# Down products over 192 columns, another order of the first loads and splits, and identity products in TensorE's first waits

## What was changed

The product of the low hidden part in `down` takes 192 columns in place of 256. The combines of VectorE that stood between and behind the score statistics and the score dots move ahead of these. The load of the third piece of the projection weights and that of the first expert move behind the load of the second group's tokens. Splits of the weights are put in another order, and some of them go into the first attention, on ScalarE, VectorE and GpSimd. A new helper `keep_warm(n)` issues n products of the identity with itself into bank 7 of PSUM, where nothing reads them: 10 and 5 around the first transposes of the tokens, and 2 and 5 in each round of the first attention.

```diff
@@ sync: first loads
-            load_piece(2)
-            load_expert(0)
             sp.wait_ge(S["ld_h"], 16 * NT)
             load_x(Group(None, 1))
-            for e in range(1, NE):
+            load_piece(2)
+            for e in range(NE):
                 load_expert(e)
@@ tensor
+            def keep_warm(n):
+                for _ in range(n):
+                    mm(ps[0:128, 7, 0:128], ident[:, :], ident[:, :], start=True, stop=True)
@@ tensor, down
-                    cols = 2 * D if hs is h_hi else 256
+                    cols = 2 * D if hs is h_hi else D
@@ tensor, step
                     if attn and k >= 1:
                         transpose_p(g, 2 * k - 2)
+                    if attn and not ffn and k >= 1:
+                        if k == 1:
+                            copied(pe, g, NPR - 1)
+                        keep_warm(2)
...
                     if attn and k >= 1:
                         transpose_p(g, 2 * k - 1)
+                    if attn and not ffn and k >= 1:
+                        keep_warm(5)
@@ tensor, start
+            pe.wait_ge(S["ld_h"], 16 * NT)
+            keep_warm(10)
             tokens_to_features(first)
+            keep_warm(5)
             project(first, first + 1, None)
@@ scalar, step
+                    if not ffn and k < 3:
+                        split_experts(9 + k)
@@ scalar, start
             centre(first)
-            for k in range(NPQ):
-                split_weights(k)
-            for m in range(3):
-                split_experts(m)
+            split_weights(0)
+            split_weights(1)
             rest_twice(first, "x")
-            centre(first + 1)
             features(xT, 0, 1, S["xt_pe"], first, S["xev_a"])
             features(xT, 1, 2, S["xt_pe"], first, S["xev_a"])
+            centre(first + 1)
+            split_weights(2)
             for i, n in enumerate(ACT_OUT):
                 projected(first, n)
-                if 3 <= i < len(EP):
-                    split_experts(i)
+                if 2 <= i < 11:
+                    split_experts(i - 2)
@@ vector, step
+                    if attn and not ffn and 1 <= k < PH:
+                        split_low_expert((1, 2, 6, 7, 8)[k - 1])
...
-                    for n in range(4, 7):
+                    for n in range(4, 10):
                         combine(g + -1, n)
                 if nxt2:
                     score_stats(g + 2)
                 if ffn:
-                    for n in range(7, 10):
+                    for n in range(10, CS):
                         combine(g + -1, n)
                 if nxt2:
                     score_dots(g + 2)
-                if ffn:
-                    for n in range(10, CS):
-                        combine(g + -1, n)
@@ vector, start
-            for k in range(NPQ):
-                split_low(k)
+            split_low(0)
+            split_low(1)
...
+            split_low(2)
             for n in DVE_OUT:
                 projected(first, n)
-                if n == 3:
-                    for m in range(3):
-                        split_low_expert(m)
+                if n == 7:
+                    split_low_expert(0)
...
             masks(first + 1)
-            for m in range(6, 9):
-                split_low_expert(m)
@@ gpsimd, step
+                if attn and not ffn:
+                    wait(pool, S["ld_h"], g + 1, 16 * NT, 16 * NT)
+                    for n, m in enumerate((9, 10, 11)):
+                        split_low(m, n + 4, n + 3)
@@ gpsimd, start
-            for n, m in enumerate((3, 4, 5, 9, 10, 11)):
-                split_low(m, n + 1, n + 1 - n // 3)
+            for n, m in enumerate((3, 4, 5)):
+                split_low(m, n + 1, n + 1)
```

## The program it belongs to

```python
# x (128, 125, 192)
xn = (x - mu) * rsqrt(var + 1e-5) * gamma + beta
_, idx = top_k(xn @ w + b, int(125 * 0.7))              # 87 kept
h = take_along_axis(x, idx[..., None], axis=1)
q, k, v = split(layernorm(h) @ w_qkv, 3)                # 12 heads of 64
h = h + (softmax(q @ k.T * 64 ** -0.5) @ v) @ w_out + b_out
y = layernorm(h)
probs = sigmoid(y @ router_w + routing_bias)            # 3 routed experts, the best 2, weights normalised
expert = lambda gate, up, down: (silu(y @ gate) * (y @ up)) @ down   # 192 -> 384 -> 192
out = h + expert(shared) + sum_e(combine_w[e] * expert(routed[e]))
```

## Baseline

| | before |
|---|---|
| median of 3 runs | 2215.61 us (2214.83 to 2219.05) |
| profiled execution, its own time | 2217.13 us |
| span of its profile | 2215.4 us |
| TensorE busy (products / weight loads) | 2146.9 us (97%) / 2046.7 us (92%) |
| VectorE, ScalarE, GpSimd busy | 79%, 61%, 36% |
| share of the chain that ended last, TensorE | 95% |
| that of the down products (L512) alone | 15% |

### Profiler output for the unedited kernel

How to read it: one execution, slowest core, us unless ns; L and a number is a source line. 1 busy time by engine, 2 the same in 40 slices (tenths; PEclk the granted TensorE clock), 3 DMA queues, 4 the chain that set the end, 5 groups by cost and what they waited for, 6 DMA issues and landing times.

```text
span 2215.4 us, 59856 instructions
## 1 busy us (share of the span) xinstructions
PE 2146.9 (97%) x18560; PEld 2046.7 (92%) x18560; DVE 1754.6 (79%) x5497; ACT 1345.3 (61%) x5244; POOL 786.6 (36%) x1179
## 2 busy tenths in 40 slices
PE   3699999999999999999999999999999999999997
PEld 3599999999999999999999999989999999999997
DVE  5688788888788788788888788878788888788775
ACT  4576556666555676556676556666556676556672
POOL 3133333433333333333333333433333333323323
PEclk9599999999999999999999999999999999999998
DMA  6011111011111011110011110011110011110000
GB/s 172 22 33 38 37 36 30 11 31 36 36 36 31 8 33 36 36 34 26 17 31 36 36 35 26 15 31 36 36 32 23 17 36 36 36 33 24 14 21 10
DMA packets 60803, 72.25 MB, mean 33 GB/s; under 512 B 14820, under 2 KB 46820, under 8 KB 60760
## 3 DMA queue, kind: packets, MB, share of 16 engines
q1 hardware_dynamic: 51544, 63.02, 10.5%
q0 software_dynamic: 9216, 8.69, 1.7%
HBM read 28.78 MB, written 8.55 MB: 17 GB/s over the span
## 4 chain that ended last, share of the span: by engine, by line
PE 95%; issue 1%; DMA 1%; ACT 1%; DVE 1%; POOL 1%; SPq 0%; POOLq 0%; DVEq 0%; ACTq 0%
PE ps L494 28%; PE ps L512 15%; PE ps L422 14%; PE ps L425 8%; PE ps L445 7%; PE ps L470 7%; PE ps L453 7%; PE ps L529 5%; PE ps L530 2%; PE ps L385 2%; PE ps L367 1%; DMA qk<-in_L_ffn_router_w_dram 1%; DMA h<-in_x_dram,idx 1%; ACT p L637 0%; PE ps L377 0%
## 5 line engine op out<-in xcount | busy, mean ns | idle before, releaser
L1206 POOL TENSOR_TENSOR h_lo<-th,h_hi 128x348 fp32r<-128x348 f32 x384 | 356.2, 945 | 459.4 <-ACT h_hi L656 458.4
L494 PE MATMUL ps<-yT,w_hi 128*128 128x348 f32 x1536 | 496.2, 324 | 0.0
L637 ACT ACTIVATE p<-ps,nmx 87x87 f32<-87x87 f32 x1536 | 487.0, 335 | 12.0 <-DVE nmx L875 10.9
L494 PE MATMUL ps<-yT,w_rest 128*128 128x348 f32 x1536 | 370.5, 323 | 0.0
L512 PE MATMUL ps<-w_down,h_hi 128*116 128x384 f32 x1152 | 331.2, 343 | 0.0
L637 ACT ACTIVATION_READ_ACCUMULATOR p<-ps,nmx 87x1 f32 x1536 | 320.3, 209 | 0.0
L494 PEld LDWEIGHTS ps<-yT,w_hi 128*128 128x128 f32 x1536 | 292.3, 190 | 0.0
L1147 POOL DMA_INDIRECT h<-in_x_dram,idx x96 | 126.3, 1316 | 458.0 <-issue 426.0
L494 PE MATMUL ps<-yT,w_lo 128*128 128x348 f32 x768 | 277.3, 361 | 6.1 <-DVE th L897 4.1
L494 PEld LDWEIGHTS ps<-yT,w_rest 128*128 128x128 f32 x1536 | 269.9, 189 | 0.0
L512 PE MATMUL ps<-w_down,h_lo 128*116 128x256 f32 x1152 | 260.8, 281 | 0.0
(11 more groups left out here) (133 smaller groups left out, 4814.3 us busy)
## 6 DMA issues: line engine op xcount, KB each, us to landing
v<-vt SPq DMA_DIRECT2D x64, 240.0 KB
xt<-in_x_dram SPq DMA_DIRECT2D x32, 336.0 KB
v<-vt SPq DMA_DIRECT2D x64, 144.0 KB
out_dram<-acc SPq DMA_DIRECT2D x32, 252.0 KB
v<-vt SPq DMA_DIRECT2D x64, 48.0 KB
v<-vt SPq DMA_DIRECT2D x64, 39.0 KB
v<-vt SPq DMA_DIRECT2D x64, 30.0 KB
h<-in_x_dram,idx POOLq DMA_INDIRECT x96, 4.0
```

Source lines behind the costliest of these rows:

```text
L494: last = mm(dst, w[:, c0:c0 + 128], yT[:, xk, :], start=(k == 0), stop=(k == 4))
L637: af(p[:, u % 2, b, :], ps[0:KEEP, u % 2, b * KEEP:(b + 1) * KEEP], ACT.Exp, scale=-1.0, bias=nmx[:, u // 2 % 2, u % 2, b:b + 1], accum_ou ...
L1206: q.tensor_tensor(h_lo[:, c, :], th[:, c % 4, :], h_hi[:, c, :].bitcast(F32), ALU.subtract).then_inc(S["h_los"], 1)
```

## Timing with the edit

Faster: a run takes 1.8% less time than it did.

The changed kernel takes 2177.9 us (median of 4 runs, 2177.13 to 2179.03) against 2217.26 us before (median of 4): a ratio of 0.9824, 95% interval 0.9807 to 0.9841. The forecast was 2184 us.

The account below looks back on a forecast made before the run. TensorE was taken to set the time nearly everywhere, busy without a pause from about 120 us on. The sum was 2215.6 - 20 (down products) - 12 (start) = 2183.6, rounded to 2184 us, between 2171 and 2198.

Parts of the forecast that it names:

- the start: From the beginning through the first attention: 12 us gained, from an earlier first row maximum and a first attention at full clock.
- The down pair: Down products of 384 and 256 columns: a pair falls from 0.293 to about 0.275 us, 1,152 times, 20 us.
- The regrouped combines: VectorE's combines around the score statistics and dots: they only keep VectorE clear of the narrower product and add nothing.
- The first row maximum: VectorE, at 62.70 us behind splits of expert weights: about 8 us sooner with these moved, held back by expert loads.
- the stall that was feared: First projection: ScalarE stalls on expert loads now queued later; part of the strongest contrary case, 2222 us; slower, chance 0.02.
- The first attention at full clock: First attention, 36.9 us at half clock: identity products keep the clock up, winning 8 us; moved splits give back about 4.
- six rounds could each win about 1.4 us: Rounds of the first attention, with identity products in TensorE's waits keeping the clock up: 8 us together.

## Afterwards

### Why the prediction was right in its total, and where its terms were off

The change made the kernel 39 us faster (2217.26 to 2177.9 us, ratio 0.9824, interval 0.9807 to 0.9841), and the main cause is the down products over 192 columns: with that edit alone the kernel took 2198.5 us against 2216.6, 18 us less. The forecast was 32 us, 20 from the down products and 12 from the start. The trace shows about 20 for the down products, of which some 3 need the regrouped combines, 16.5 at the start, and 1 more in two steps that are long in either kernel. That the total came within about 6 us is in part luck: the first attention gave less than forecast, and parts of the start that the forecast left out gave more than was missing.

**The down pair, forecast 0.018 us shorter, 20 us in all.** Right in its size, and not for the narrow product alone. TensorE is busy for 98% of the span, and a regular step, from one group's projection to the next, became shorter by what its products saved: 66.26 us became 65.63, 0.63 us for 36 pairs, 0.0175 us a pair. The forecast took this from the output projection, which already ran 384 beside 192 columns, 0.27 us a pair (its 1,152 times 0.018 are 20.7, put as 20), and not from the columns, by which 64 of them at 2.4 GHz would be 0.0267 us a pair and 31 us in all. With 224 columns a step took 65.77 us: the first 32 columns were paid in full (0.0133 us a pair), the next 32 with 0.0038 us. The reason that the forecast gave, that a narrower product hides less of the next weight load, is not shown: no run here measures the load alone. The profile records each of these loads at 178 to 179 ns in both kernels, with products running meanwhile, and so does not tell what the load adds.

The Trainium skill, "TensorE: Matmul & The Clock Gate", section "LDWEIGHTS (loading the stationary operand)", gives the load of P weight columns as P / 1.2 ns, whatever the rows. By that 116 columns would take 97 ns, an estimate, the time of 232 columns at 2.4 GHz. The runs agree with it in kind, as the gain fades below 224 columns, and not in size: by it the first 32 columns would have saved 0.010 us a pair and the next 32 nothing.

**The regrouped combines, forecast to keep VectorE clear and to add nothing.** They do keep VectorE clear of the products, but that is worth something, so "add nothing" failed. With the narrow product but the old order of the combines a step took 65.73 us, 0.10 more, because the products then met a bank that VectorE had not yet emptied. Over 32 steps that is about 3 us. In the old kernel that wait did not arise: its groups of six down products started every 0.87 to 0.89 us throughout, so the longer products came late enough.

**The first row maximum (VectorE's, which opens the first attention), forecast 8 us sooner.** Too small. Without the identity products it came at 50.92 us in place of 62.61, 11.7 us sooner. Five of these were won before the first projection (its first product at 33.50 us in place of 38.53), on parts of the change that the forecast left out. The router's rows, no longer followed by two more loads in the queue, landed at 17.4 to 17.8 us in the three kernels profiled with the new order of loads and at 20.0 to 21.1 in the three with the old; they let the gather go, which landed 2.8 us sooner (26.75 in place of 29.54). And ScalarE copies the features ahead of centring the next group: the projection followed the gather after 6.8 us in place of 9.0. The other 6.7 us are the term that the forecast meant, splits that no longer stand ahead of the row maximum: it followed the start of its scores after 1.9 us in place of 8.2. Of the stall that was feared, ScalarE waiting for expert loads, the trace has 0.32 us.

**The first attention at full clock, forecast 8 us less 4 for the splits.** The sign was right, the sizes were not. From the first row maximum to the transposes behind the attention the kernel before takes 36.9 us, with the identity products alone 33.1, with all of the change but them 38.8, with the whole change 35.4. So the identity products won 3.4 to 3.8 us, and what else was changed cost 1.9 to 2.3. These are single executions: the kernel with 224 columns, whose first attention is the same program as that of the whole change, took 36.5. The step that failed is "six rounds could each win about 1.4 us". At full clock a round is no longer set by TensorE: it takes 4.9 us even without the moved splits, 0.9 less than before, and the scores wait 0.51 us for ScalarE's exponentials. And the first round stayed at the low clock: TensorE waited 2.87 us ahead of it for those exponentials, and then its identity products ran at half speed as well, five of them in 2.2 us, which made the round 7.0 us long where it had been 5.8.

Nor do the splits account for the cost. Without the identity products 1.65 of the 1.9 us are one wait for a gather: it was issued 11 us sooner than in the old kernel (from 53.1 us in place of 64.5), now beside the loads of the output weights and of further tokens, and its last part took 7.4 us to land where the old kernel's took 4; that these loads are what slowed it was not tried. VectorE stood idle for 2.57 us until then, and the second round took 7.44 us in place of 5.79. In the whole change that wait is 1.22 us and does not delay the row maximum; of its 2.3 us 0.8 lie in the longer first round, and 1.2 in two later rounds in which ScalarE waited 0.5 to 0.6 us for row maxima that VectorE took late, with splits before them.

**What the sum left out.** The clock that is held also serves what lies around the attention. With the identity products the first products of the first projection last 0.34 us from the start, without them 0.52, and the row maximum follows 15.7 us behind the start of that projection in place of 17.4. (The profile's granted clock reads 1.00 there in both kernels; it is the products' pace that differs.) From the transposes to the next projection, with the first output projection between, it takes 7.0 us in place of 8.9. Together with the attention's 3.4 us the identity products gain 6.9 us in the trace (98.60 to 91.70) and 6.2 by the medians (2184.1 to 2177.9).

On the clock the Trainium skill, "TensorE: Matmul & The Clock Gate", section "What's actually happening", says that "the default state is throttled, and activity releases the throttle". The runs agree: the same attention ran at a granted clock of 0.50 without the identity products and at 1.00 with them from 60 us on.

### What to carry to other kernels

Take the price of a narrower product from a place of the same kernel that already runs that shape: columns alone would have given 31 us where the pace beside it gave 20. When TensorE gets faster, look at who empties its PSUM banks, for a wait that its slowness hid. Products that only hold the clock help where they fill a wait; here those that began behind a wait of 2.87 us ran slowly themselves and lengthened the round they stood in. And ask what a transfer meets when it comes sooner: a gather that went out 11 us sooner took 7.4 us to land in place of 4, beside loads that it had not met before.

### What the runs showed of the hardware that was not expected

VectorE became busier by 53 us (1754.6 to 1808.0) with hardly any more work to do. The regrouped combines put one of the four score dots of a step beside GpSimd's sum of the outputs; it then takes 1.57 us in place of 0.35. The timelines of VectorE and of GpSimd in the changed kernel:

```profile
285.71 0.35 DVE L796 CUSTOM_DVE_ANT_0 xt<-xt,gw 125x192 f32<-125x192 f32 x1
...
285.98 1.57 DVE L796 CUSTOM_DVE_ANT_0 xt<-xt,gw 125x192 f32<-125x192 f32 x1
```

```profile
285.88 1.47 POOL L1223 TENSOR_TENSOR acc<-acc 116x576 f32<-116x576 f32 x1
```

The mean of the dots rose from 352 to 635 ns over 128 of them, 36 us of the 53; the normalising of the tokens, from 452 to 544 ns over 192, makes most of the rest. It is off the path: a regular step is still shorter by what the down products save. The Trainium skill, "GPSIMD Engine Reference", section "1. Specifications", says that GpSimd shares its SBUF interfaces with VectorE, with contention where a VectorE instruction has two SBUF inputs. The trace agrees, as the dot reads two such inputs.

Two steps of an execution, in every kernel profiled here, are 2.1 to 4.1 us longer than the others. In the gather of each of them the second of the three indirect loads is issued 3.4 to 3.9 us behind the first, where 0.30 is usual. The timeline of GpSimd in the changed kernel, one long step and the next:

```profile
706.23 1.28 POOL L1158 DMA_INDIRECT h<-in_x_dram,idx  x1 [3.72 <-issue]
...
772.42 1.28 POOL L1158 DMA_INDIRECT h<-in_x_dram,idx  x1 [0.30 <-issue]
```

What holds it was not tried. In the six kernels the two add 4.4 to 8.1 us together, so that gains of a few us are better read from regular steps than from the total.
